# Third layer's mixture of experts: routed experts over sorted rows, shared experts dense

**Profiler page.** How to read it: one execution, slowest core, us unless ns; L and a number is a source line. 1 busy time by engine, 2 the same in 40 slices (tenths; PEclk the granted TensorE clock), 3 DMA queues, 4 the chain that set the end, 5 groups by cost and what they waited for, 6 DMA issues and landing times. The chain is left out here.

```text
span 1817.4 us, 27427 instructions
## 1 busy us (share of the span) xinstructions
PE 1530.0 (84%) x9332; PEld 1198.5 (66%) x9332; DVE 1030.9 (57%) x2283; ACT 770.6 (42%) x1782; POOL 182.1 (10%) x566
## 2 busy tenths in 40 slices
PE   5577779989876857767799999999969999999967
PEld 3454457763545724445578888888857888878756
DVE  5678655557575658898456666666653333323334
ACT  3677533325313336676244333433334333333323
POOL 0000000000253000000000000000003333333110
PEclk9899889979796876797699999999988999999998
DMA  7211021100000012110221111111020000000000
GB/s 237 83 56 51 20 84 48 59 1 1 1 1 1 0 49 80 46 46 35 87 73 63 56 56 55 55 55 55 1 116 1 1 1 1 0 0 1 1 1 24
DMA packets 32453, 72.61 MB, mean 40 GB/s; under 512 B 3555, under 2 KB 14179, under 8 KB 30581
## 3 DMA queue, kind: packets, MB, share of 16 engines
q1 hardware_dynamic: 32372, 71.57, 11.2%
HBM read 64.15 MB, written 7.41 MB: 39 GB/s over the span
## 5 line engine op out<-in xcount | busy, mean ns | idle before, releaser
L723 PE MATMUL bank<-layer_experts_x_parts,yer_experts_weight_parts 128*128 128x512 f32 (+1 forms) x1584 | 388.7, 395 | 2.4 <-ACT layer_experts_work L774 2.4
L723 PEld LDWEIGHTS bank<-layer_experts_x_parts,yer_experts_weight_parts 128*128 128x128 f32 (+1 forms) x1584 | 278.9, 182 | 72.2 <-ACT layer_experts_work L774 3.0
L736 PEld LDWEIGHTS bank<-yer_experts_weight_parts,yer_experts_hidden_parts 128*128 128x128 f32 (+1 forms) x1584 | 205.7, 190 | 21.8 <-DVE yer_experts_hidden_parts L850 6.9
L736 PE MATMUL bank<-yer_experts_weight_parts,yer_experts_hidden_parts 128*128 128x256 f32 (+1 forms) x1584 | 212.3, 283 | 5.6 <-DVE yer_experts_hidden_parts L850 5.6
L357 PE MATMUL bank<-ident,layer_attention_work 128*128 128x128 f32 x640 | 147.0, 336 | 82.4 <-DVE layer_attention_work L476 52.9
L838 DVE TENSOR_TENSOR layer_experts_work<-bank,layer_experts_work 128x512 f32<-128x512 f32 (+1 forms) x132 | 91.1, 690 | 184.2 <-ACT layer_experts_work L782 184.2
L357 PEld LDWEIGHTS bank<-ident,layer_attention_work 128*128 128x128 f32 x640 | 81.5, 162 | 147.6 <-ACT layer_attention_work L420 71.6
L782 ACT ACTIVATE layer_experts_work<-bank 128x512 f32<-128x512 f32 (+1 forms) x132 | 78.7, 596 | 185.5 <-PE bank L723 185.5
L430 ACT ACTIVATE layer_attention_work<-bank 128x128 f16<-128x128 f32 (+3 forms) x256 | 112.0, 437 | 94.4 <-PE bank L367 93.5
L790 ACT ACTIVATE yer_experts_hidden_parts<-layer_experts_work 128x512 fp32r<-128x512 f32 (+1 forms) x132 | 83.5, 633 | 155.1 <-DVE layer_experts_work L843 155.1
L470 DVE TENSOR_REDUCE layer_attention_work<-bank 128x1 f32<-128x128 f32 (+3 forms) x256 | 125.0, 488 | 41.4 <-PE bank L350 36.2
(11 more groups left out here) (289 smaller groups left out, 2246.1 us busy)
## 6 DMA issues: line engine op xcount, KB each, us to landing
layer_experts_ring<-in_l_gu SPq DMA_DIRECT2D x10, 1280.0 KB, 5.8
layer_attention_big<-qk_parts SPq DMA_DIRECT2D x128, 96.0 KB
layer_experts_combine_b<-combine_weights SPq DMA_DIRECT2D x18, 512.0 KB, 3.8
layer_experts_ring<-in_l_down SPq DMA_DIRECT2D x10, 640.0 KB, 7.1
qk_parts<-layer_attention_big SPq DMA_DIRECT2D x8, 768.0 KB, 6.3
layer_attention_big<-qk_parts SPq DMA_DIRECT2D x64, 64.0 KB
layer_experts_ring<-in_l_gu SPq DMA_DIRECT2D x8, 352.0 KB, 4.2
layer_attention_wq<-in_l_wq SPq DMA_DIRECT2D x1, 2048.0 KB, 9.8
```

Of the source, the lines that this page charges most:

```text
L723: last = pe.matmul(c.bank[2 * (k % 2) + m][0:rows, :], split_weights(ch, 0, a)[:, kk, m, :], x_parts[:, b, kk, half * 512:(half + 1) * 512 ...
L736: last = pe.matmul(Y[t // 2][:, (t % 2) * D:(t % 2 + 1) * D], hidden_parts[0:rows, a, k % 2, q * P:(q + 1) * P], split_weights(k // 2, 1, ...
```

**Timings so far.**

- time, median of 3 runs: 1813.69 us (1812.26 to 1820.58)
- profiled execution, span: 1817.4 us
- PE busy: 1530.0 us (84%)
- DVE busy: 1030.9 us (57%)
- ACT busy: 770.6 us (42%)
- HBM read, written: 64.15 MB, 7.41 MB

**Task.**

```python
x = x + _L2_ffn_ref(_layernorm(x, axis=-1), ...)

def _L2_ffn_ref(x, w_router, wg, wu, wd, sg, su, sd):
    E, TOPK, H, I, NSH = (8, 2, 256, 640, 2)
    ...
    scores = jax.nn.sigmoid(logits)
    topk_w, topk_i = jax.lax.top_k(scores, TOPK)
    topk_w = topk_w / jnp.sum(topk_w, axis=-1, keepdims=True)
    comb = jnp.zeros((T, E), dtype=xt.dtype)
    comb = comb.at[jnp.arange(T)[:, None], topk_i].add(topk_w.astype(xt.dtype))
    gate = jax.nn.silu(jnp.einsum('th,eih->tei', xt, wg))
    up = jnp.einsum('th,eih->tei', xt, wu)
    expert_out = jnp.einsum('tei,ehi->teh', gate * up, wd)
    out = jnp.einsum('te,teh->th', comb, expert_out)
    sgate = jax.nn.silu(jnp.einsum('th,jih->tji', xt, sg))
    sup = jnp.einsum('th,jih->tji', xt, su)
    out = out + jnp.einsum('tji,jhi->th', sgate * sup, sd)
```

**Patch.** Only the shared experts keep the dense, split units (20 of them). The routed ones work on 2048 token rows sorted by expert, each expert's rows padded to a multiple of 128: 23 tiles, of which the last can be empty. VectorE and TensorE find each row's place, GpSimd scatters the normalised rows to DRAM, SyncE loads them tile by tile. For each tile TensorE transposes the rows, multiplies them by the weights of the tile's expert in plain float32, with the expert's number read into a register, transposes the hidden values and multiplies by the down weights. Results go to DRAM; GpSimd gathers two rows for each token, and VectorE adds them with their weights. All routed weights stay in SBUF. To make room, the early weights' memory is released before this part, and the MLP weights of the fourth layer are loaded at the start of the fourth layer's attention, whose first work on ScalarE and TensorE is a sum over these weights.

```diff
+TILES_ROUTED = 2 * TOK // P + 7
+SLOTS = TILES_ROUTED * P
...
+    def tensor_count(self, pe, ranks, counts):
+        c, E = self.c, self.E
+        pe.wait_ge(self.s["chosen"], 1)
+        flat = self.both.rearrange("p t e -> p (t e)")
+        pe.matmul(ranks[:, 0:NT * E], c.upto, flat, start=True, stop=False)
+        for back in range(1, NT):
+            pe.matmul(ranks[:, back * E:NT * E], c.ones, flat[:, 0:(NT - back) * E],
+                      start=False, stop=(back == NT - 1))
+        for t in range(NT):
+            last = pe.matmul(counts[:, 0:E], c.ones, self.both[:, t, :], start=(t == 0), stop=(t == NT - 1))
+        last.then_inc(self.s["counted"], 1)
...
+    def gpsimd_scatter(self, pool, rows):
+        c = self.c
+        pool.wait_ge(c.rows_zero, 16)
+        pool.wait_ge(self.s["placed"], 1)
+        for t in range(NT):
+            for k in range(2):
+                pool.indirect_dma_start(
+                    rows, bass.IndirectOffsetOnAxis(ap=self.index[:, k, t:t + 1], axis=0),
+                    c.xn[:, t, :], None).then_inc(self.s["scattered"], 16)
...
+    def vector_choose(self, dve):
+        link, E = self.link, self.E
+        for k, of in enumerate((self.probs, self.left[0])):
+            for t in range(NT):
+                last = dve.match_replace(self.left[k][:, t, :], self.lists[k][:, t, :], of[:, t, :], -1.0)
+            link(last)
+        flat = lambda ap: ap.rearrange("p t e -> p (t e)")
+        dve.tensor_scalar(flat(self.both), flat(self.left[1]), 0.0, None, ALU.is_lt)
+        link(dve.tensor_scalar(self.chosen[:, 0, :], flat(self.left[0]), 0.0, None, ALU.is_lt))
+        dve.tensor_tensor(self.chosen[:, 1, :], flat(self.both), self.chosen[:, 0, :], ALU.subtract)\
+            .then_inc(self.s["chosen"], 1)
+        dve.wait_ge(self.s["chosen"], 1)
...
+    def vector_place(self, dve, ranks, counts, counts_taken):
+        link, E = self.link, self.E
+        dve.wait_ge(self.s["counted"], 1)
+        dve.tensor_copy(self.place.rearrange("p t e -> p (t e)"), ranks[:, 0:NT * E])
+        dve.tensor_scalar(self.padded_int, counts[:, 0:E], float(P - 1), None, ALU.add)\
+            .then_inc(counts_taken, 1)
+        dve.wait_ge(counts_taken, 1)
+        link(dve.tensor_scalar(self.padded_int, self.padded_int, 7, 7, ALU.arith_shift_right,
+                               ALU.logical_shift_left))
+        link(dve.tensor_copy(self.padded, self.padded_int))
+        link(dve.tensor_tensor_scan(self.ends, self.ones, self.padded, 0.0, ALU.mult, ALU.add))
+        link(dve.scalar_tensor_tensor(out=self.base, in0=self.ends, scalar=-1.0, in1=self.padded,
+                                      op0=ALU.add, op1=ALU.subtract))
+        link(dve.tensor_tensor(self.place, self.place, self.base.unsqueeze(1).to_broadcast([P, NT, E]),
+                               ALU.add))
+        link(dve.tensor_tensor(self.picked, self.chosen,
+                               self.place.rearrange("p t e -> p (t e)").unsqueeze(1)
+                               .to_broadcast([P, 2, NT * E]), ALU.mult))
+        link(dve.tensor_reduce(self.pos, self.picked.rearrange("p k (t e) -> p k t e", e=E), AX.X, ALU.add))
+        dve.tensor_copy(self.index, self.pos).then_inc(self.s["placed"], 1)
+        link(dve.tensor_tensor(self.before[0:1, :, :],
+                               self.starts[0:1, :].unsqueeze(2).to_broadcast([1, TILES_ROUTED, E]),
+                               self.ends[0:1, :].unsqueeze(1).to_broadcast([1, TILES_ROUTED, E]),
+                               ALU.is_ge))
+        link(dve.tensor_reduce(self.owner[0:1, :], self.before[0:1, :, :], AX.X, ALU.add))
+        dve.tensor_scalar(self.owner_int[0:1, :], self.owner[0:1, :], float(E - 1), None, ALU.min)\
+            .then_inc(self.s["table_ready"], 1)
...
 def layer2_experts(nc, c):
-    mixture(nc, c, "l2f", L2_EXPERTS, c.l2_router, c.l2_router_loaded, c.dram["l2_gu"],
-            c.dram["l2_down"], c.combine_dram[0:10], SigmoidRouting())
-
+    name, routed, shared, inter = "l2f", 8, 2, 640
+    CH = inter // P
+    GU, DOWN = DC * 2 * inter, CH * D
+    c.xn = c.part_sb("xn", [P, NT, D])
...
+    ALL = c.part_sb("experts", [P, routed, GU + DOWN])
+    gu_all = ALL[:, :, 0:GU].rearrange("p e (k m n) -> p e k m n", k=DC, m=2)
...
+    G = [bank[0:3], bank[4:7]]
+    TX, TH = bank[3], bank[7]
...
+        def _(sp):
+            for ch in range(SLOT):
+                load_chunk(sp, ch)
+            load_expert(sp, 0)
+            for ch in range(SLOT, CHUNKS):
+                sp.wait_ge(s["weights_split"], 2 * (ch - SLOT) + 2)
+                load_chunk(sp, ch)
+                load_expert(sp, ch - SLOT + 1)
+            sp.wait_ge(d.s["scattered"], 16 * 2 * NT)
+            def load_rows(j):
+                if j >= 2:
+                    sp.wait_ge(s["rows_turned"], j - 1)
+                sp.dma_start(rows[:, j % 2, :], xs_dram[j * P:(j + 1) * P, :]).then_inc(rows_loaded[j % 2], 16)
+            load_rows(0)
+            load_rows(1)
+            for j in range(NJ):
+                if j + 2 < NJ:
+                    load_rows(j + 2)
+                sp.wait_ge(s["y_ready"], j + 1)
+                sp.dma_start(ys_dram[j * P:(j + 1) * P, :], y[:, j % 2, :]).then_inc(y_stored[j % 2], 16)
...
+                pool.wait_ge(y_stored[i], 16 * ((NJ + 1 - i) // 2))
+            for t in range(NT):
+                for k in range(2):
+                    pool.indirect_dma_start(
+                        got[:, t, k, :], None, ys_dram,
+                        bass.IndirectOffsetOnAxis(ap=d.index[:, k, t:t + 1], axis=0))\
+                        .then_inc(gathered[t], 16)
...
+            pe.wait_ge(s["x_split"], NT // 2)
+            for k in range(UNITS):
+                if k == COUNT_AT:
+                    pe.wait_ge(s["counts_taken"], 1)
+                gate_up(k)
+                if k == COUNT_AT - 1:
+                    pe.wait_ge(s["hidden_ready"], k)
+                    d.tensor_count(pe, bank[2 * ((k + 1) % 2)], bank[2 * ((k + 1) % 2) + 1])
+                if k >= 2:
+                    down(k - 2)
+            for k in (UNITS - 2, UNITS - 1):
+                down(k)
+            pe.wait_ge(d.s["table_ready"], 1)
+            def turn_rows(j):
+                pe.wait_ge(rows_loaded[j % 2], 16 * (j // 2) + 16)
+                if j >= 1:
+                    pe.wait_ge(s["rows_ready"], j)
+                for k in range(DC):
+                    last = pe.transpose(TX[:, k * P:(k + 1) * P], rows[:, j % 2, k * P:(k + 1) * P], c.ident)
+                last.then_inc(s["rows_turned"], 1)
+            def first(j, e):
+                pe.wait_ge(s["rows_ready"], j + 1)
+                if j >= 2:
+                    pe.wait_ge(s["mixed"], 2 * j - 3)
+                for m in range(2):
+                    for k in range(DC):
+                        last = pe.matmul(G[j % 2][m][:, :], rowsT[:, j % 2, k, :],
+                                         gu_all[:, bass.ds(e, 1), k, m, 0:512],
+                                         start=(k == 0), stop=(k == DC - 1))
+                last.then_inc(s["first_done"], 1)
+            def second(j, e):
+                if j >= 2:
+                    pe.wait_ge(s["mixed"], 2 * j - 2)
+                    pe.wait_ge(s["y_ready"], j - 1)
+                for k in range(DC):
+                    last = pe.matmul(G[j % 2][2][:, 0:2 * P], rowsT[:, j % 2, k, :],
+                                     gu_all[:, bass.ds(e, 1), k, :, 512:640],
+                                     start=(k == 0), stop=(k == DC - 1))
+                last.then_inc(s["second_done"], 1)
+            def turn_hidden(j):
+                pe.wait_ge(s["mixed"], 2 * j + 2)
+                if j >= 1:
+                    pe.wait_ge(s["hiddenT_ready"], 2 * j)
+                for n in range(CH):
+                    out = TH[:, n * P:(n + 1) * P] if n < 4 else TX[:, 2 * P:3 * P]
+                    last = pe.transpose(out, mixed[:, n * P:(n + 1) * P], c.ident)
+                last.then_inc(s["hidden_turned"], 1)
+            def routed_down(j, e):
+                pe.wait_ge(s["hiddenT_ready"], 2 * j + 2)
+                for n in range(CH):
+                    last = pe.matmul(G[j % 2][2][:, 2 * P:2 * P + D], mixedT[:, n, :],
+                                     down_all[:, bass.ds(e, 1), n, :], start=(n == 0), stop=(n == CH - 1))
+                last.then_inc(s["y_done"], 1)
+            owner = lambda j: pe.value_load(d.owner_int[0:1, j:j + 1], min_val=0, max_val=routed - 1)
+            pe.wait_ge(s["hidden_ready"], UNITS)
+            pe.wait_ge(s["shared_added"], 1)
+            turn_rows(0)
+            pe.wait_ge(expert_loaded, 16 * routed)
+            held = owner(0)
+            first(0, held)
+            second(0, held)
+            turn_rows(1)
+            for j in range(NJ):
+                if j + 1 < NJ:
+                    coming = owner(j + 1)
+                    first(j + 1, coming)
```

(227 more changed lines are left out.)

166 lines of the change are left out of this document (added).

**Estimate beforehand.** TensorE was taken to set the pace where the change acts. Kernel before 1814, minus 334 for dense units, plus 214 for tiles, plus 50 once only, gave 1744 us; predicted 1745 us, range 1710 to 1795.

**Effect.** The edit saved 5.6% of the run time.

The kernel now takes 1714.12 us (median of 4 runs, 1710.94 to 1717.36) against 1812.97 us (median of 4, 1808.73 to 1820.58). The ratio is 0.9439, with a 95% interval of 0.9407 to 0.9472: faster by 99 us.

The account below looks back on a forecast made before the run.

Parts of the forecast that it names:

- 80 dense units leave; routing inside the rest: Routed mixture: 80 units at 4.17 us leave TensorE's path, saving 334 us; routing inside the shared units adds some 10 us of stalls.
- 23 tiles, with seam and first tile: Routed experts: 23 tiles at 9.3 us add 214 us; the seam and the first tile add 9 us once.
- tail: After the tiles: last store, 16 row gathers and adds, where nothing overlaps, estimated 25 us.
- start of the fourth layer: Next layer loads its MLP weights at its start, ahead of the first sums: 6 us.
- The loads of the routed weights: Expert loads of 15.7 MB should hide behind 83 us of shared work.
- the two waits forecast at a tile's end: At each tile end PE waits for copies of y and next rows; with the expert-number read, 1.1 us.
- The work's price of 0.94 us for a product: In the tiles: a 128x512 plain float32 product costs 0.94 us, from the query projection; half for 256 columns.
- A transpose: In each tile: seven transposes at 0.17 us each, 1.2 us together.
- The gathers: In the tail: each gather on GpSimd, found in no row, was given somewhat over 1 us.
- the way to a slower kernel near 1932 us: Waits inside tiles drop TensorE's granted clock to 0.50; a tile takes 17.5 us; chance of a slower kernel 0.08.

Follow-up runs that it names:

- run 64: Kernel after the change with its tile loop repeated 64 times instead of 23, reusing tile j modulo 23: 2056.97 us, against 1819.05 us for the kernel before.

**Why the prediction was right, and where its terms were off.**

The forecast was 1745 us in a range of 1710 to 1795, from 334 us saved and 264 us added. Measured were 1714 us: direction and range held, the range only by 4 us, and the gain of 99 us was larger than the 69 forecast. The range held in part by luck: the tiles came out 28 us cheaper, and two slowdowns that were not in the sum, a lower clock in the next layer (5.5 us) and the clearing store (3.9 us), took back 9 of it. Without these the time would have been near 1705 us by estimate, below the range. By the pair of traces, in us:

| term | forecast | traces |
|---|---|---|
| 80 dense units leave; routing inside the rest | -334 + 10 | -333.8 (425.2 to 91.4) |
| 23 tiles, with seam and first tile | 214 + 9 | 195.0 |
| tail | 25 | 22.7 (26.9, 4.2 before) |
| start of the fourth layer | 6 | 11.5 (37.9, 26.4 before) |
| clearing store in the first layer | none | 3.9 (233.8, 229.9 before) |
| the rest: router products (-2.3), the third layer's attention (-5.1) | none | -7.5 |
| sum | -70 | -108 |

**The main cause of the gain.** Each row is multiplied by the weights of its own two experts and not of all eight: 23 tiles of 128 rows instead of 64. A dense unit cost 4.17 us, and 80 of them left (334 us); what replaced them took 195.0 us. With the loop run 64 times, as without sorting, the kernel took 2057 us beside 1819 us for the kernel before, at 8.37 us for each further tile. So the plain float32 products, the resident weights and the weighting moved to the end do not together give the gain. Row for row a tile is even dearer: it does the work of 1.25 dense units (five chunks of channels for a quarter of the 512 rows), 5.2 us at their price, in 8.37. Plain float32 is part of that: a product of 512 columns took 0.857 us, while in the dense units 9,216 float32r columns took 4.17 us, 0.232 us for 512 or 0.695 for the three passes that a split product needs. One plain product costs 3.7 times one float32r pass. The Trainium skill (FP8 and Floating Point Precision, TensorE Precision Notes) puts true FP32 at four passes through the array; the ratio here agrees with it roughly.

**The dense units.** That TensorE paced them, and that 80 of them are worth 334 us, came out to the microsecond. Stalls of 10 us for the routing were added to the 20 that stay, and there this step failed: TensorE idled for 0.2 of their 91.4 us. They did take 8.0 us more than 20 x 4.17, of which 3.5 us were the products that count rows and some 3.4 us a lower clock (0.83 in the first 10 us, 0.71 in the 5.8 us behind the counting). But the old 100 took 8.2 us more than 100 x 4.17 too, 3.3 us of it in waits for their own routing, so nothing came on top. The loads of the routed weights hid behind the shared work, as forecast: TensorE's longest wait at the seam, 1.58 us, was for VectorE's addition of the shared result.

**The tile.** The forecast was 9.3 us, 8.2 of work and 1.1 of waits; it took 8.37, 7.75 of work and 0.62 of waits. Both were sized too high. Of the two waits forecast at a tile's end, for the copy of the results and then for the copy of the next rows, the rows show only the second. The work's price of 0.94 us for a product came from the busy time of two recorded matmuls that overlap; their spacing, 0.43 us in the same trace before, gives 0.857. A transpose took 0.108 us, the step from one to the next, not 0.17. Four products of 512 columns, seven of 256 and seven transposes make 7.2 us by these steps; the other 0.55 us of work lie at the changes from one group to the next. That TensorE's own work sets the tile was right: with half the input channels of the gate and up products left out, 2.14 us of TensorE's work, the period fell from 8.37 to 6.65 us; a wait of 0.43 us for VectorE's copy of the turned hidden values took the rest, so the copies are close behind TensorE. Seam and tiles together came to 195 and not 223 us, the largest miss: 192.5 us are 23 times 8.37, which leaves 2.5 for the seam and the first tile where 9 were forecast.

**The tail.** Forecast at 25 us more, measured 22.7. The gathers were guessed at somewhat over 1 us each; GpSimd spent 0.96 us on each and 0.3 us between them, 20 us for 16, with no work for TensorE beside them, as forecast. The Trainium skill (DMA: Bandwidth & Descriptors, Specifications) gives about 1 us to the first byte for transfers issued by GpSimd; no run here shows a first byte, only landings, a median of 2.8 us after the issue.

**The next layer's start.** The wait for the MLP weights was forecast at 6 us; with the sums over them moved behind the projections 5.6 us came back. What the forecast had not seen was the clock: after 35.9 us without a product (the tail and the first 9 us of this layer) TensorE was at 0.50, 1.2 GHz, and the key and value projections took 10.5 us instead of 6.85, the query projection 8.9 instead of 7.0. With zeros multiplied in the meantime the clock was 1.00 there and they took 6.9 and 7.0 us. Loads are not the cause: before the change the key and value projections took 6.85 us beside 376 GB/s, after it 10.5 beside 130. The 5.6 us of wait and the 5.5 us of slower projections make 11.1 of the 11.5 us. The Trainium skill (TensorE: Matmul & The Clock Gate, Part 1) says that the throttled state is the default and that activity releases it; these runs agree, with 0.50 behind the idle stretch and 1.00 where products of zeros filled it. The forecast had placed a lower clock inside the tiles, as the way to a slower kernel near 1932 us; there it stayed at 1.00.

**The first layer.** The store that clears 2.9 MB (13.8 us to landing) was not in the sum. It delays the first attention's stores and loads: the end of that attention moved from 229.9 to 233.8 us, and to 227.9 us with the store issued behind them.

**What stays open.** The traced pair differs by 9 us more than the medians. The part that moves most without any change to it is the third layer's attention, 247.4 us in the trace before and 241.7 to 245.8 us in six traces with the change or a variant of it. Its length goes with its granted clock: three traces at 0.77 and 0.78 took 245.7 to 247.4 us, four at 0.82 to 0.85 took 241.7 to 243.3. The router products behind it likewise took 7.0 us at 0.50 before and 4.7 at 0.77 after. What makes the clock differ there was not tried, so these 7.4 us are not counted as the change's.

**What to carry to other kernels.**

Price a multi-record instruction by the step from one to the next, not by the busy time of its group: here 0.857 and not 0.94 us. Where sorted rows replace dense experts, compare (tiles after padding x price of a tile) with the dense units: here 23 tiles paid and 64 would not have. Then look outside the stage for what the sorting drags along: the gather that nothing overlaps, the clock behind it, weights loaded later for lack of memory, and a clearing store in somebody else's queue cost some 38 us of the gain, of which about 7, 6 and 6 us came back, read from the stages, in three single edits (products of zeros in the tail, the sums over those weights later, the clearing store later).

**What the hardware showed unexpectedly.**

An expert's number read into a register, and weights addressed by it, cost nothing visible: of 8.37 us a tile TensorE idles 0.62, for a copy. The read stands ahead of that wait and may hide in it; no run leaves it out. A gather of 128 rows of 1 KB holds GpSimd for 0.96 us, and the next follows 0.3 us later. A transfer can delay work it has nothing to do with: with the clearing store ahead the first score product started at 50.6 us, with the store issued later at 44.1. And TensorE's clock fell here without an idle stretch on record: through 3.5 us of counting products of 8 to 64 columns the rows show TensorE busy without a gap at 1.00, and the 5.8 us behind them had 0.71.
